# Routing each batch during cross attention by one-hot tables, and gathering the rows of each expert tile

### Which function is being tuned?

```
x = x + self_attention(layernorm(x))
x = x + cross_attention(layernorm(x), context)        # 16 heads of 16
h = layernorm(x)
gate_logits = h @ gate_w + gate_b                     # 8 experts
topk_vals, topk_idx = top_k(gate_logits, 2)
topk_w = softmax(topk_vals)
comb = sum(one_hot(topk_idx, 8) * topk_w[..., None], axis=2)
y = gelu(h @ w1[e] + b1[e]) @ w2[e] + b2[e]           # 256 -> 1024 -> 256, every expert e
x = x + sum over e of y[e] * comb[e]
```

### What does the change do?

The attention buffers are laid out anew, so that the places of six experts' weights come free when self attention is over; SyncE loads w1 or w2 of one expert after each batch of cross attention, and ScalarE's queue loads the other five pieces after the last batch. Routing is done batch by batch, two to four batches behind cross attention: `choose` (GpSimd) ranks a batch's 8 logits per row, `count` (TensorE) counts, `running` (VectorE) adds to the running counts, `locate` (GpSimd) makes two one-hot arrays per choice, of the row's position in a tile and of its cell (expert and tile of the expert), `tabulate` (TensorE) multiplies them into a table of 112 cells x 128 positions that holds row numbers, and `add_table` (VectorE) adds it up. The last batch's share of `choose` and `locate` is done on VectorE. A product of the table with a one-hot map of cells to tiles then gives every tile its list of rows. Normalised rows and weights go to `rows3` in HBM, twice, in the order of the rows; there is no scatter and no filled `slots`. In the expert stage GpSimd gathers the rows of each tile from `rows3` by an indirect DMA with that list, beside its scatter-add. TensorE's loop over the tiles is unchanged. The queries' parts are stored by SyncE's queue in place of ScalarE's.

```diff
--- before.py
+++ after.py
...
-    body(Batch(1, 0), MIDDLE)
-    with eng.Fori(1, B // 2 - 1) as i:
+    body(Batch(1, 0), THIRD)
+    body(Batch(1, 1), FOURTH)
+    body(Batch(2, 0), MIDDLE)
...
+            def keep_rows(b):
+                sp.wait_ge(x_done, b.n + 1)
+                sp.dma_start(out[bass.ds(b.n * S, S)], X[:, at(b.n), :].rearrange("s b d -> s (b d)")).then_inc(out_set, 16)
+                sp.wait_ge(h3_ready, b.n + 1)
+                for k in range(TOP):
+                    sp.dma_start(rows3[bass.ds(b.n * S + k * T, S), 0:D], h3[b.u][:]).then_inc(rows_out[b.u], 16)
+            def keep_weights(b):
+                sp.wait_ge(w_step, b.n * 3 + 3)
+                for k in range(TOP):
+                    sp.dma_start(rows3[bass.ds(b.n * S + k * T, S), D:ROW], wk[b.u][:, k, :]).then_inc(wk_out[b.u], 16)
...
+                    sp.dma_start(q_spread[:, c * P:c * P + P, :].rearrange("t p s -> p t s"), qparts[:, :, c, :]
+                                 ).then_inc(q_out[c], 16)
                 for c in range(DC):
...
+            def early_w1(e):
+                sp.dma_start(w1[:, at(e)].rearrange("p e c f -> p (e c) f"),
+                             t["w1"][at(e)].rearrange("e (c p) f -> p (e c) f", p=P)).then_inc(we_in, 16)
+            def early_w2(e):
+                sp.dma_start(w2[:, at(e)].rearrange("p e f d -> p (e f) d"),
+                             t["w2"][at(e)].rearrange("e (f p) d -> p (e f) d", p=P)).then_inc(we_in, 16)
...
             load_context(Batch(0, 0))
             spread(Batch(0, 0), True, False)
             spread(Batch(0, 1), True, False)
-            with sp.Fori(1, B // 2 - 1) as i:
-                for u in range(2):
-                    spread(Batch(i, u), False, False)
-            spread(Batch(B // 2 - 1, 0), False, False)
-            spread(Batch(B // 2 - 1, 1), False, True)
-            sp.wait_ge(x_done, B)
-            for g in range(4):
-                sp.dma_start(out[4 * g * S:(4 * g + 4) * S].rearrange("(b s) d -> s b d", s=S), X[:, 4 * g:4 * g + 4, :]
-                             ).then_inc(out_set, 16)
-            with sp.Fori(0, E) as e:
-                sp.dma_start(w1[:, at(e)].rearrange("p e c f -> p (e c) f"),
...
-            def load_tile(j):
-                sp.wait_ge(x_turned[j.u], j.i)
-                sp.dma_start(xt[j.u][:], slots[bass.ds(j.n * P, P), 0:D]).then_inc(xt_in[j.u], 16)
+            spread(Batch(1, 0), False, False)
...
+            def spread_and_keep(b, piece, last):
+                spread(b, False, last)
+                if piece:
+                    piece(b.i - 2)
+                m = b.prev().prev().prev()
+                keep_rows(m)
+                keep_weights(m.prev())
+            with sp.Fori(2, EARLY_E + 1) as i:
+                spread_and_keep(Batch(i, 0), early_w1, False)
+                spread_and_keep(Batch(i, 1), early_w2, False)
+            spread_and_keep(Batch(B // 2 - 1, 0), early_w1, False)
...
+            def choose(b):
...
+                step(pool.tensor_tensor(over[:], other, own, ALU.subtract), True)
+                pool.tensor_scalar(tie[:], over[:], 0.0, None, ALU.is_equal)
+                step(pool.tensor_scalar(over[:], over[:], 0.0, None, ALU.is_gt))
+                step(pool.tensor_tensor(tie[:], tie[:], order8[:, 0], ALU.mult))
+                step(pool.tensor_tensor(over[:], over[:], tie[:], ALU.add))
...
+                pool.tensor_scalar(choice[b.u][:, 0], lrank[:], 0.0, None, ALU.is_equal)
+                step(pool.tensor_scalar(choice[b.u][:, 1], lrank[:], 1.0, None, ALU.is_equal))
+                step(pool.tensor_tensor(pick_l[:], lgb[:].unsqueeze(1).broadcast_to([S, TOP, E]), choice[b.u][:], ALU.mult))
...
+            def locate(b):
...
+                    f = pool.tensor_tensor(found[:, w], run[b.u][:, 2 * w:2 * w + 1, :].broadcast_to([S, TOP, E]),
+                                           choice[b.u][:], ALU.mult)
+                step(f)
...
+                step(pool.tensor_tensor(entry_of[:], entry[:, at(b.n), :].rearrange("s b k -> s (b k)"), pos_of[:],
+                                        ALU.subtract), True)
+                pool.wait_ge(l_done, tabled)
+                for k in range(TOP):
+                    pool.tensor_scalar(at_pos[:, k], iota[:], pos_of[:, k:k + 1], None, ALU.is_equal)
+                for k in range(TOP):
+                    f = pool.tensor_scalar(at_cell[:, k], iota[:, 0:CELLS], cell_of[:, k:k + 1], entry_of[:, k:k + 1],
+                                           ALU.is_equal, ALU.mult)
+                f.then_inc(cell_step, 1)
+            def cross_batch(b, place):
+                if place > SECOND:
+                    root_rows(b.prev().prev())
+                if place < LAST and place != FIRST:
+                    split_batch(b.next())
+                if place > SECOND:
+                    choose(b.prev().prev())
+                if place > THIRD:
+                    locate(b.prev().prev().prev())
+            over_batches_and_drain(pool, cross_batch)
+            last = Batch(B // 2 - 1, 1)
+            root_rows(last)
...
+            def gather(j, first):
+                u = j.u
+                if not first:
+                    pool.wait_ge(x_turned[u], j.i)
+                    pool.wait_ge(w_set, j.n - 1)
+                    pool.wait_ge(xt_in[u], j.i * 16)
+                pool.tensor_copy(gi[u], rows_i[:, bass.ds(j.n, 1)]).then_inc(gi_set[u], 1)
+                indexed = held(j.i + 1)
+                pool.wait_ge(consts, 16)
+                pool.wait_ge(gi_set[u], indexed)
+                pool.indirect_dma_start(xt[u], None, rows3, bass.IndirectOffsetOnAxis(gi[u], 0)).then_inc(xt_in[u], 16)
+            def keep_w(j):
+                u = j.u
+                landed, weighed = held((j.i + 1) * 16), held(j.i * 1)
+                pool.wait_ge(consts, 16)
+                pool.wait_ge(xt_in[u], landed)
+                pool.wait_ge(ys_weighed[u], weighed)
+                pool.tensor_copy(w_row[u], xt[u][:, D:D + 1]).then_inc(w_set, 1)
+            def add_rows(j, first):
+                u = j.u
+                pool.wait_ge(added[u], j.i * 16)
+                pool.tensor_copy(si[u], outs_i[:, bass.ds(j.n, 1)]).then_inc(si_set[u], 1)
+                pool.wait_ge(w_set, j.n + 1)
+                pool.wait_ge(ys_ready[u], j.i + 1)
+                pool.tensor_tensor(ys[u][:], ys[u][:], w_row[u].broadcast_to([P, D]), ALU.mult).then_inc(ys_weighed[u], 1)
+                before_it, this = held((j.i + u) * 16), held(j.i + 1)
+                pool.wait_ge(consts, 16)
+                if not first:
+                    pool.wait_ge(added[1 - u], before_it)
+                pool.wait_ge(si_set[u], this)
+                pool.wait_ge(ys_weighed[u], this)
+                pool.indirect_dma_start(out, bass.IndirectOffsetOnAxis(si[u], 0), ys[u][:], None,
+                                        compute_op=ALU.add).then_inc(added[u], 16)
+            pool.wait_ge(idx_ready, 1)
             for u in range(2):
-                pool.wait_ge(hs_kept[u], B)
-            pool.wait_ge(filled, 16)
-            for k in range(TOP):
-                pool.wait_ge(rows_set, k + 1)
-                for b in range(B):
-                    pool.indirect_dma_start(slots, bass.IndirectOffsetOnAxis(slot[:, k, b:b + 1], 0), rows_all[:, b, :], None).then_inc(scattered, 16)
-            def add_rows(j, first):
-                u = j.u
-                pool.wait_ge(meta_in[u], (j.i + 1) * 16)
...
+            gather(j0.next(), True)
+            keep_w(j0)
+            pool.wait_ge(idx_ready, 2)
+            keep_w(j0.next())
+            gather(Batch(1, 0), False)
+            add_rows(j0, True)
+            with pool.Fori(0, NT // 2 - 1) as i:
                 for j in (Batch(i, 1), Batch(i + 1, 0)):
+                    keep_w(j.next())
+                    gather(j.next().next(), False)
                     add_rows(j, False)
+            j = Batch(NT // 2 - 1, 1)
+            keep_w(j.next())
+            gather(j.next().next(), False)
+            add_rows(j, False)
+            add_rows(j.next(), False)
...
+                act.wait_ge(hsT_kept, B)
             over_batches(act, self_batch)
             over_batches_and_drain(act, cross_batch)
-            turn_rows(1)
-            act.wait_ge(route, 3)
-            act.activation(ex[:], ex[:], ACT.Exp).then_inc(route_exp, 1)
+            act.wait_ge(x_done, B)
...
+            def count(b):
+                pe.wait_ge(top_step, b.n * TOPS + SEL_STEP)
+                pe.wait_ge(l_added, below(b.n - 1))
+                pe.matmul(bank[4][0:S, P:P + E], before[:], sel[:], start=True, stop=True)
...
+            def tabulate(b):
+                pe.wait_ge(run_ready, upto_all(b.n + 2))
+                pe.wait_ge(l_added, b.n)
+                pe.wait_ge(cell_step, (b.n + 1) * CELL_STEPS)
+                for k in range(TOP):
```

(152 more changed lines are left out.)

543 lines of the change are left out of this document (326 added, 217 removed).

### What does the profiler show before the change?

One profiled execution on the slowest core, in us unless ns is written; L12 is line 12 of the kernel. 1 busy time (PEld: TensorE's weight loads), 2 busy tenths in 40 slices (PEclk: granted clock), 3 DMA queues, 4 the chain that ended last, 5 costly groups with the idle time before them and its releaser, 6 DMA issues.

```text
span 1070.5 us, 22945 instructions
## 1 busy us (share of the span) xinstructions
PE 888.2 (83%) x6858; PEld 650.7 (61%) x6859; DVE 549.9 (51%) x1759; ACT 418.9 (39%) x988; POOL 361.8 (34%) x491
## 2 busy tenths in 40 slices
PE   0789999999866998889988898670099999999996
PEld 0667777777544666666666666470056766767764
DVE  3347877777826567677676777351022222222221
ACT  1725555545512454555545555320022322223221
POOL 3743443443423244222442232115512232232232
PEclk9999999999966899999999999755599999999998
DMA  9600000000034345555456653398334444444442
GB/s 216 193 1 3 0 0 0 0 0 0 11 85 96 96 107 118 126 120 102 105 118 124 123 97 85 98 372 292 98 92 119 108 120 115 108 127 109 108 127 49
DMA packets 84864, 106.19 MB, mean 99 GB/s; under 512 B 28584, under 2 KB 72136, under 8 KB 84808
## 3 DMA queue, kind: packets, MB, share of 16 engines
q1 hardware_dynamic: 65456, 94.75, 33.2%
q0 software_dynamic: 6576, 8.29, 4.9%
q10 hardware_dynamic: 12800, 2.75, 1.2%
HBM read 78.78 MB, written 26.98 MB: 99 GB/s over the span
## 4 chain that ended last, share of the span: by engine, by line
PE 53%; issue 13%; POOL 12%; DVE 10%; ACT 7%; ACTq 1%; DMA 1%; DVEq 1%; POOLq 1%; SPq 0%
PE banks L1132 12%; PE banks L1151 11%; PE banks L799 4%; POOL big L516 3%; POOL big L518 3%; PE banks L961 3%; PE banks L1143 3%; PE banks L834 3%; POOL slots L568 3%; ACT big L618 3%; PE banks L951 2%; POOL big L520 2%; PE banks L846 2%; DVE big L1274 2%; PE banks L1006 2%
## 5 line engine op out<-in xcount | busy, mean ns | idle before, releaser
L1388 DVE TENSOR_REDUCE big<-banks 112x1 f32<-112x375 f32 x256 | 134.8, 542 | 81.1 <-PE banks L974 80.4
L668 ACT ACTIVATE big<-banks 125x336 f32<-125x336 f32 x256 | 110.4, 453 | 83.2 <-PE banks L994 68.1
L1132 PE MATMUL banks<-big,xT 128*128 x280 | 128.9, 604 | 1.1 <-DVE xT L1557 0.6
L1151 PE MATMUL banks<-big,work 128*128 x560 | 126.8, 379 | 0.8 <-ACT work L757 0.8
L752 ACT ACTIVATE work<-work 128x512 f32<-128x512 f32 x70 | 43.0, 630 | 197.7 <-DVE work L1565 197.7
L1565 DVE TENSOR_TENSOR work<-banks,work 128x512 f32<-128x512 f32 x70 | 45.3, 687 | 142.7 <-DMA work<-in_b 132.2
L1151 PEld LDWEIGHTS banks<-big,work 128*128 128x128 f32 x560 | 103.7, 190 | 13.7 <-issue 1.1
L994 PEld LDWEIGHTS banks<-big,work 108*125 108x125 bf16 x768 | 83.2, 141 | 41.5 <-ACT big L668 27.5
L516 POOL TENSOR_TENSOR big<-big 128x375 f32<-128x375 f32 (+1 forms) x48 | 38.7, 806 | 205.9 <-ACT big L696 205.0
L974 PE MATMUL banks<-work,big 96*112 96x375 bf16 x256 | 89.2, 349 | 22.4 <-DVE big L1388 13.4
L994 PE MATMUL banks<-big,work 108*125 108x112 bf16 x768 | 87.8, 224 | 20.5 <-ACT big L668 20.3
(11 more groups left out here) (170 smaller groups left out, 1553.5 us busy)
## 6 DMA issues: line engine op xcount, KB each, us to landing
work<-in_b SPq DMA_DIRECT2D x35, 640.0 KB, 3.8
work<-k_spread SPq DMA_DIRECT2D x192, 93.8 KB, 3.2
big<-in_w SPq DMA_DIRECT2D x16, 1024.0 KB, 12.8
k_spread<-big SPq DMA_DIRECT2D x32, 281.2 KB, 3.2
big<-q_spread SPq DMA_DIRECT2D x96, 56.0 KB, 2.8
slots<-fill SPq DMA_DIRECT2D x1, 4644.0 KB, 17.6
xt<-slots SPq DMA_DIRECT2D x36, 128.0 KB, 2.0
big<-in_ctxT SPq DMA_DIRECT2D x16, 281.2 KB, 3.6
```

What stands on the lines that cost most here:

```text
L668: act.activation(xprobT[n % 8][:], bank[2 + n % 2][0:KBS, 0:KB * S], ACT.Exp, scale=SCALE).then_inc(xexp_done, 1)
L1132: m = pe.matmul(bank[2 + k][:, :], xT[j.u][:, c, :], w1[:, at(e), c, k * HALF:(k + 1) * HALF].rearrange("p e f -> p (e f)"), start=(c == 0 ...
L1151: m = pe.matmul(bank[6 + j.u][:, 0:D], hidT[j.u][:, f, :], w2[:, at(e), f, :].rearrange("p e d -> p (e d)"), start=(f == 0), stop=(f == FC ...
L1388: dve.tensor_reduce(nmax_x[:, n:n + 1], bank[n % 2][0:S, 0:KV], AX.X, ALU.max, negate=True).then_inc(xmax_done, 1)
```

### How fast was the old version?

| | before |
|---|---|
| time, median of 3 runs | 1074.45 us |
| time of the profiled execution | 1072.37 us |
| span of the profiled execution | 1070.5 us |
| TensorE (PE) busy | 888.2 us (83%) |
| VectorE (DVE) busy | 549.9 us (51%) |
| ScalarE (ACT) busy | 418.9 us (39%) |
| GpSimd (POOL) busy | 361.8 us (34%) |

### What happened to the run time?

Run time went up by 22.9%.

The changed kernel takes 1322.5 us (median of 4 runs, 1318.0 to 1327.6) against 1075.5 us for the kernel before (median of 4 runs, 1074.3 to 1078.0): a ratio of 1.229, 95% interval 1.223 to 1.236. It is slower by 247 us. The profiled execution has a span of 1325.7 us against 1070.5 us.

A forecast was written before the change was run, and what follows sets the result against it. The prediction took the expert tiles to be bound by a loop through GpSimd's scatter-add and gather; 1074.5 - 60 (gap) + 117 (expert tiles) + 15 (cross attention) = 1146 us, 8 in 10 between 1100 and 1195.

The forecast's parts named there:

- The gap between the stages: Between last residual and first expert tile's turn: 29 us in place of 88.8, removing about 60 us.
- some 50 dependent small steps: Between cross attention and experts: last batch's routing, table lookup, 5 MB of weights beside it and one gather, 29 us.
- the forecast's price for a gather in the loop: Expert tiles: about 1.0 us to issue a gather and 1.7 us for it to land.
- The loop of an expert tile: Expert tiles: turn, outputs, scatter-add, copies and gather take 11.6 us against 7.98; 3.6 us more for some 32 tiles, 117 us.
- could also bring the clock down now and then: Expert tiles: the idle hole of 3.6 us in each tile might lower the clock; no separate time in the sum.
- Cross attention: Cross attention: about ten small operations each for TensorE and VectorE per batch; TensorE busy 326 of 372 us, so 15 us added.
- GpSimd nearly full: Cross attention: GpSimd, busy 115 of 372 us, gets some 38 further small steps per batch, which nearly fill it.
- The way to the other side: Expert tiles: gathers land before TensorE wants them because GpSimd frees earlier; about 1030 us; chance of faster 0.10.

### Why was the prediction wrong?

**What sets the outcome.** The kernel got 247 us slower, although the gap between cross attention and the experts got 60 us shorter, for two reasons. First, in GpSimd's program the gather of tile j+2 came behind the scatter-add of tile j-1, so TensorE stood idle for 3.2 to 3.5 us in each tile and then ran at a lowered clock: with the gathers issued one tile earlier, and nothing else changed, the kernel took 1118.2 us in place of 1322.5. Second, two new waits of TensorE for VectorE in cross attention let its clock fall, to a mean of 0.74: with two small VectorE steps moved earlier, and nothing else changed, the clock was 0.97 and the kernel took 1262.2 us. With both moves it took 1056.8 us, against the 1078.6 us of the kernel before on the same chip. The one-hot routing and the gathers as such were worth their cost, if by little; their places in two programs were not.

**What failed in the forecast.** It was 1146 us, 176 us too low. Two of its steps failed. It gave the stages up to the end of cross attention 15 us, where they lost 109.5, and the expert stage 117 us, where it lost 206. Both times most of the missing part hangs on TensorE's granted clock, which the forecast named for the expert tiles alone and put at nothing in its sum.

**The gap between the stages: right in number.** The forecast was 29 us in place of 88.8, a saving of about 60 us. It measured 28.8 us. The forecast gave only the sum for its "some 50 dependent small steps", so an agreement to 0.2 us is in part luck. One piece of it can be compared: the first gather took 5.2 us from the start of its issue to the turn (818.83 to 824.06 us), while the forecast's price for a gather in the loop was 2.7 us.

**The loop of an expert tile: right in mechanism, too small in size.** The forecast said that turn, outputs, scatter-add and gather form a loop of 11.6 us, against 7.98 us per tile before. The loop was there, and the terms behind the outputs came out: 3.7 us up to the end of the scatter-add (3.8 before), 1.1 us for two small copies (forecast 1.2), 1.0 us for issuing the gather (1.0), 1.8 us for landing (1.7). The step that failed is the first term, from the turn to the end of the outputs, taken over at the 3.8 us of the kernel before. It measured 6.0 us in one of the shorter tiles and 6.6 us on average. Of the 2.7 us that this is above 3.8, 2.0 are the outputs at a lowered clock (5.6 us on average in place of 3.62). The other 0.8 us are that the outputs began 1.0 us after the start of the turn in place of 0.2 us; what holds them back there is not shown by the traces. The forecast had said only that the hole "could also bring the clock down now and then". It came down in tile after tile, at the end of each hole, to a mean of 0.86 over the stage. The measured loop is 14.2 us on average, and the stage lost 206 us, not 117.

The Trainium skill, in "TensorE: Matmul & The Clock Gate" (section "HAM oscillation — how this bites in real kernels"), describes matmul loops whose pauses for data drop the clock again and again. The trace agrees: a granted clock of 1.00 in a pause of 3.39 us, then 0.63 and 0.81 in the two stretches behind it. With the gathers one tile earlier, and so without the hole, the stage ran at 0.98.

**Cross attention: the step that failed most.** The forecast saw GpSimd nearly full, priced the added matmuls, and put 15 us on the stage for work. It measured 109.5 us. What was not priced at all were the semaphores between TensorE and VectorE that came with the work. In one batch that was followed, TensorE waited 1.1 us for a table addition that VectorE did only after head 5's maximum, and 0.9 us for gate logits that VectorE did only after four steps of splitting maxima. The clock then went from 1.00 to 0.50. It did so once per batch, for 13 to 17 us in the middle of the stage, and a batch took 29 us in place of 22.2. With the two VectorE steps moved, 70 of the 109.5 us were gone. That these two waits set the loss is shown by this; why two waits of 1 us near each other do it, where one of 1.1 us per batch does not, is open. In the kernel before, two added waits of 0.6 us changed nothing in the time, and with waits of up to 1.1 us at the same heads the clock fell in four batches and the kernel took 1101.0 us in place of 1072.6. Both waits can be read from the diff, by asking at each new wait of TensorE what VectorE has to finish first.

**What is left besides the two causes: 39 us, not 15.** With both moves the last residual still comes 39 us later than in the kernel before (724.8 us against 685.7), against the 15 us of the forecast: 4 us up to the first residual of cross attention, 26 us over the next 13 batches, 8 us over the last two. Some 14 of the 26 us are two batches whose clock fell behind waits of 2.0 and 1.4 us for the rows of the queries, which the change stores from another queue; the forecast did not have these waits. How the rest divides into work and waits was not taken apart.

**GpSimd nearly full: wrong, and harmless.** The forecast said that some 38 further small steps per batch would nearly fill GpSimd. It got 35 (45 in place of 10 per batch), and was busy 220 of 375 us in this stretch of cross attention, and with the clock restored 222 of 319 us. It appears in none of the lists of TensorE's waits in cross attention.

**The way to the other side.** The strongest way that was named, gathers that land in time, would have given about 1030 us by the forecast. With the gathers alone mended the kernel took 1118.2 us, 88 us more, because cross attention kept its loss. With the waits of cross attention mended too it took 1056.8 us, so that price was 27 us low even then, most of it the 24 us by which the stages up to the last residual still lose more than the 15 us of the forecast.

### What carries over to other kernels?

When a change adds a transfer to an engine's program, follow one full loop through every engine in program order: a transfer that needs nothing but a free buffer should stand ahead of the instruction that waits for the newest result, not behind it. When it adds a wait to TensorE, price not only the wait but the clock behind it, from rows of the same kernel at either level; here 2 us of waiting cost 7 us per batch. For small steps that another engine does for TensorE, look at what stands ahead of them in that engine's program: two of them, moved ahead of four others and one head earlier, were worth 60 us here.

### What did the runs show of the hardware that was not expected?

The granted clock, once down in cross attention, stayed at 0.50 over 31.6 us although TensorE was then never idle, and the total of idle time did not tell which kernel would lose its clock. With 18.1 us of waits in 267 us the changed kernel ran at 0.74, with 29.7 us of waits the one with moved VectorE steps ran at 0.97. The longest fall of the latter came right behind its longest wait, of 3.3 us, with 13.7 us at 0.51; with the gathers moved too, waits of 2.0 and 1.4 us were followed by 13.7 and 10.2 us at 0.51. In the kernel before, added waits of at most 0.6 us left the clock at 0.97, and waits of up to 1.1 us brought it to 0.90. On GpSimd, two indirect DMAs per tile (1.6 us with addition, 1.0 us for the gather) fitted beside full TensorE tiles of 7.98 us without slowing them, once the gathers were issued one tile earlier.
